# Old states and neighbour sums stored cell by cell: a spiral scan, self-attention twice, a spiral scan, on 8 NeuronCores

## The chip, the cores and the metric

The kernel runs on the eight cores of one Trainium2 chip (two dies of four cores). The batch of 64 images is cut into eight parts, so each core works on 8 images and the cores exchange nothing. The metric is the device time of the slowest core in microseconds (us). Engines are named as in the profile: PE is TensorE's matmul part and PEld its weight loads, DVE is VectorE, ACT is ScalarE, POOL is GpSimd, SP issues DMAs.

## The reference, cut to what matters

Every image is a grid of 32 x 32 cells with 128 channels each. The first and the last of four layers walk the cells in a spiral from the middle outwards. Each step reads the cell and the mean of its neighbours, as they then stand, and adds a vector to the cell. The two layers between them are self-attention over the 1,024 cells of an image.

```python
def step(g, inp):                                # layers 0 and 3
    ci, ni, nm, nc = inp
    local = g[:, ci, :]
    nb = g[:, ni, :]
    neigh = (nb * nm[None, :, None]).sum(axis=1) / nc
    u = jnp.concatenate([local, neigh], axis=-1)
    y_sc = jnp.tanh(u @ w1 + b1) @ w2 + b2       # w1: 256 x 256
    g = g.at[:, ci, :].set(local + y_sc[:, None] * w_y[None, :])
    return (g, None)

q, k, v = x @ Wq + bq, x @ Wk + bk, x @ Wv + bv  # layers 1 and 2, per image
attn = jax.nn.softmax(jnp.einsum('bnd,bmd->bnm', q, k), axis=-1)
out = gamma * jnp.einsum('bnm,bmc->bnc', attn, v) + x   # gamma 1 in layer 2
```

## The kernel before, in words

**Layout.** Channels lie on the 128 partitions. Three buffers of 32 KB per partition hold a float32 word for every image and cell: `state[0]`, `state[1]` and `near`, the sum of a cell's neighbours. In all three an image's 1,024 cells lie side by side, and the same cell of the next image is 4,096 bytes on. The cells are numbered so that those which are worked on together are mostly evenly spaced.

**Levels.** A scan is 1,024 dependent steps per image, but a cell needs only its neighbours. Cells are put into 123 levels (0 to 122) so that all cells of a level can be done at once, for all 8 images. A level has 17 cells at first, 11 at level 32, 8 at 56, 4 at 88 and 1 at the end, so its operations are 136 down to 8 columns wide. Levels are taken by twos into batches for the part of the matmuls that doesn't depend on the last steps.

**One level on the engines.** PE multiplies `hidden` (the tanh's output, columns side by side) with `w2` (line 1300, two matmuls, one per half of the hidden units). DVE adds the result to what is ready for the next level (lines 917 and 919), ACT takes the tanh (line 1154), one instruction per half, and PE does the next level's line 1300. Meanwhile DVE adds the step to the new states (line 970), POOL adds the changed states to `near` of later cells (line 743, the late sums), and PE multiplies the old states with `w1_own` in one level and the neighbour sums with `w1_sum` in the next, for a batch of two levels (line 1267, the products). The operand of these is read cell by cell, images innermost. Where a batch has two runs of evenly spaced cells (up to level 55) a level has four such matmuls, later two. DVE scales the finished products into `ready` on every second level (line 933). A float32 matmul appears as two records of PE in the trace. The tail of the last ring has its own products, 248 columns wide (line 1289), in levels 86 and 89.

**Idle matmuls.** At the end of a level PE runs bfloat16 matmuls of 512 columns whose result is not used (line 1307). `fill` sets their number from the level's width: 1 or 2 up to level 23, 2 or 3 up to 31, none from 32 to 39, mostly 1 up to 63, 2 to 4 later. They are in PE's order behind the level's products.

**Neighbour sums.** `near` starts from sums of old states (neighbours that come later) and new states (neighbours that come first, as far as known: old state plus `b2 * w_y`). Those of levels 0 to 9 are summed before the scan, by DVE and POOL (`first_sums_of`, line 625), and those of later levels by DVE in one block (`OUTER_SUMS`) and by POOL between late sums (line 769, `CHUNK_SUMS`). All go through `first_sum`, line 612, and so carry lines 620 to 623 in the profile.

**Order.** Each engine's order is written out by hand in the functions of its block, and semaphores tie them. The input is loaded image by image (line 694), ACT copies each image into the new states and adds the bias (line 1107), and the first sums run in two groups: images 0 to 4 once five copies are done, then images 5 to 7. In attention an image's output is added in place to `state[1]` in two halves (DVE, line 1053); in its second layer ACT then copies the image to `state[0]` for the second scan, and the first group's sums run beside the attention of the last two images. The second scan starts with the last copy. DMAs of SP carry rows between partitions during attention.

## Time and profile before

| | |
|---|---|
| Time, median of 3 runs | 995.1 us (993.41, 995.1, 1022.24) |
| Span of the profiled execution, slowest core | 991.0 us, 4.1 below the median run; the execution's own time is told by its span alone |
| Spans of the eight cores | 987.9 to 991.0 us |
| PE busy | 930.4 us (94%) |
| DVE busy | 631.3 us (64%) |
| ACT busy | 470.9 us (48%) |
| POOL busy | 451.4 us (46%) |
| Products, line 1267 | 155.5 us on `near`, 153.7 us on `state` |
| Steps, line 1300 | 159.8 us |
| Idle matmuls, line 1307 | 179.9 us |

The times are those of the slowest core's profile. A busy time is the union of the records of its kind, so two overlapping records count once. The first scan lies between about 22 and 303 us, attention between 303 and 717, the second scan after that. The granted clock is TensorE's, as a share of 2.4 GHz; 0.5 is the lower of its two levels, 1.2 GHz.

### The profile page before, as it was taken

To read this page: it belongs to the slowest core of one execution; us is meant where nothing else is said; L and a number is where in the kernel's file an instruction comes from. 1 tells how busy PE (TensorE), PEld (TensorE's weight loads), DVE (VectorE), ACT (ScalarE), POOL (GpSimd) and SP (SyncE) were. 2 spreads that over 40 slices of the span, in tenths; PEclk is the share of its full clock that TensorE was granted. 3 is DMA by queue.
4 is the path that set the end of the run, shared out by engine and by line. 5 is a ranking of instruction groups with operands and counts; after the bars stand their busy time and mean duration, and the time that the engine had idled before them with its cause. 6 is when DMAs were issued, how large, how long until landed. Compare 5 with 4: busy or idle time off the path is not lost.

```text
span 991.0 us, 20575 instructions; the slowest of 8 cores (987.9 to 991.0 us)
## 1 busy us (share of the span) xinstructions
PE 930.4 (94%) x4560; PEld 636.2 (64%) x4614; DVE 631.3 (64%) x2282; ACT 470.9 (48%) x1081; POOL 451.4 (46%) x1244
## 2 busy tenths in 40 slices
PE   0799999999999899999999999999889999999998
PEld 0587789877774355555554555544478779977775
DVE  0877764555656677777777777775387765455463
ACT  1422221233333588778887888886422222123332
POOL 0746563454110155555555555556565555345210
PEclk9899975699999999999999999999999996589999
DMA  8000000000001000000000000000000000001111
GB/s 197 4 3 1 1 2 1 1 2 1 2 1 22 13 13 13 13 13 13 13 13 13 13 13 13 13 13 2 1 1 2 2 1 2 1 6 28 44 44 55
DMA packets 19413, 15.07 MB, mean 15 GB/s; under 512 B 7904, under 2 KB 16096, under 8 KB 19296
## 3 DMA queue, kind: packets, MB, share of 16 engines
q1 hardware_dynamic: 17056, 13.22, 5.6%
q10 hardware_dynamic: 2240, 0.53, 0.3%
q8 instruction: 44, 0.72, 0.3%
q14 instruction: 73, 0.60, 0.2%
HBM read 5.22 MB, written 4.33 MB: 10 GB/s over the span
## 4 chain that ended last, share of the span: by engine, by line
PE 75%; POOL 7%; issue 7%; DVE 6%; ACT 2%; DMA 2%; ACTq 0%; POOLq 0%; DVEq 0%
PE psum L1267 24%; PE psum L1307 12%; PE psum L1300 12%; PE psum L1381 9%; PE psum L1349 4%; PE psum L1404 3%; POOL probs_low L776 2%; PE psum L1363 2%; PE psum L1389 2%; PE psum L1387 2%; PE psum L1386 2%; PE psum L1418 2%; DMA b2wy<-L_conv_b 2%; DVE near L623 2%; DVE ready L933 1%
## 5 line engine op out<-in xcount | busy, mean ns | idle before, releaser
L1154 ACT ACTIVATE hidden<-pre,reach 128x40 f32<-128x40 f32 (+14 forms) x488 | 144.6, 342 | 369.3 <-DVE pre L917 256.5
L743 POOL TENSOR_TENSOR near<-near,state 128x8 f32<-128x8 f32 (+4 forms) x528 | 121.0, 250 | 259.8 <-DVE state L970 253.7
L776 POOL TENSOR_TENSOR probs_low<-probs,probs_high 128x512 fp32r<-128x512 f32 x128 | 163.9, 1281 | 160.0 <-DVE probs_high L1033 157.0
L1006 DVE TENSOR_REDUCE top<-psum 128x1 f32<-128x1024 f32 x128 | 156.5, 1224 | 65.9 <-PE psum L1363 63.7
L1300 PEld LDWEIGHTS psum<-hidden,w_wide 128*128 128x128 f32 x984 | 158.5, 211 | 59.1 <-issue 41.0
L1307 PE MATMUL psum<-idle 128*128 128x512 bf16 x608 | 179.9, 395 | 9.3 <-ACT state L1107 5.7
L1300 PE MATMUL psum<-hidden,w_wide 128*128 128x40 f32 (+15 forms) x984 | 159.8, 289 | 8.3 <-ACT hidden L1154 5.4
L1267 PE MATMUL psum<-near,w_sum 128*128 128x32 f32 (+8 forms) x728 | 155.5, 362 | 4.0 <-POOL near L623 1.9
L1176 ACT ACTIVATE probs<-psum 128x512 f32<-128x512 f32 x256 | 138.5, 595 | 41.8 <-PE psum L1349 41.1
L1182 ACT ACTIVATE psum<-psum,top 128x1024 f32<-128x1024 f32 x128 | 139.4, 1089 | 38.7 <-DVE top L1006 38.7
L1267 PE MATMUL psum<-state,w_own 128*128 128x32 f32 (+8 forms) x728 | 153.7, 360 | 0.0
L1381 PE MATMUL psum<-probs,v 128*128 128x512 f32 x256 | 138.3, 622 | 2.1 <-DVE state L1053 1.8
L1267 PEld LDWEIGHTS psum<-near,w_sum 128*128 128x128 f32 x728 | 121.4, 224 | 10.2 <-issue 6.1
L1267 PEld LDWEIGHTS psum<-state,w_own 128*128 128x128 f32 x728 | 121.9, 225 | 3.3
L917 DVE TENSOR_TENSOR pre<-psum,ready 128x32 f32<-128x32 f32 (+14 forms) x476 | 84.5, 210 | 44.8 <-PE psum L1300 44.4
L933 DVE TENSOR_SCALAR ready<-psum,reach_inverse,b_inverse 128x240 f32<-128x240 f32 (+14 forms) x236 | 86.3, 407 | 38.8 <-PE psum L1267 37.4
L1307 PEld LDWEIGHTS psum<-idle 128*128 128x128 bf16 x662 | 71.0, 115 | 54.7 <-issue 16.4
L1386 PE MATMUL psum<-probs_high,v_high 128*128 128x512 f32 x128 | 102.0, 797 | 0.0
L970 DVE SCALAR_TENSOR_TENSOR state<-psum,wy_col,state 128x16 f32<-128x16 f32 (+8 forms) x400 | 99.0, 282 | 2.5 <-PE psum L1300 2.1
L919 DVE SCALAR_TENSOR_TENSOR pre<-psum,ready 128x16 f32<-128x16 f32 (+1 forms) x182 | 31.1, 172 | 76.2 <-PE psum L1300 70.7
L1033 DVE CAST probs_high<-probs 128x512 fp32r<-128x512 f32 x128 | 54.2, 424 | 36.5 <-ACT probs L1176 34.7
L623 POOL TENSOR_TENSOR near<-state,near 128x16 f32<-128x16 f32 (+29 forms) x226 | 71.4, 347 | 2.0
(106 smaller groups left out, 900.0 us busy)
## 6 DMA issues: line engine op xcount, KB each, us to landing
state<-x_cells SPq DMA_DIRECT2D x8, 512.0 KB, 11.0
kq<-kq SPq DMA_DIRECT2D x32, 128.0 KB, 2.4
y_cells<-state SPq DMA_DIRECT2D x7, 512.0 KB, 3.2
kq<-shift_row SPq DMA_DIRECT2D x64, 4.0 KB
y_cells<-state SPq DMA_DIRECT2D x2, 256.0 KB, 2.6
w_own<-L_conv_w ACTq DMA_DIRECT2D x2, 128.0 KB, 10.6
w_sum<-L_conv_w ACTq DMA_DIRECT2D x2, 128.0 KB, 11.7
shift_row<-turned SPq DMA_DIRECT2D x16, 8.0 KB, 1.3
```

The lines of the kernel that those rows point to most:

```text
L743: nc.gpsimd.tensor_tensor(target, target, by_cell(state[1 - n % 2], term, step, k), ALU.add).then_inc(late_summed, 1)
L776: nc.gpsimd.tensor_tensor(probs_low[n % 2][:], probs[u % PROBS], probs_high[n % 2][:], ALU.subtract).then_inc(probs_split, 1)
L970: ins = nc.vector.scalar_tensor_tensor(cells, rings(y_ps(lv), column, k), wy_col[n][:], cells, ALU.mult, ALU.add)
L1006: nc.vector.reduce_max(top[i % 2][:, m:m + 1], rows_ps[m % 2][:], AX_X, negate=True).then_inc(row_max, 1)
L1154: nc.scalar.activation(hidden[lv % 2][h][:, 0:wide], source[:, h, 0:wide], ACT.Tanh, scale=reach[n][:, h:h + 1]).then_inc(tanh_done, 1)
L1176: nc.scalar.activation(probs[u % PROBS], keys_ps[u % 2], ACT.Exp).then_inc(probs_ready, 1)
L1182: nc.scalar.activation(rows_ps[m % 2][:], rows_ps[m % 2][:], ACT.Exp, bias=top[i % 2][:, m:m + 1], accum_out=total[i % 2][:, m:m + 1]).the ...
L1267: mm = nc.tensor.matmul(out, weights[:, tile(h)], cells, start=source is not near and h + column == 0, stop=source is near, skip_group_che ...
L1300: mm = nc.tensor.matmul(y_ps(lv)[:, 0:wide], w2_wide[n][h][:], hidden[lv % 2][h][:, 0:wide], start=(h == 0), stop=(h == HALVES - 1))
L1307: nc.tensor.matmul(idle_ps, idle[:, 0:P], idle[:], start=True, stop=True)
L1381: nc.tensor.matmul(mix_ps, v[i % 2][:, t], probs[u % PROBS], start=(m == 0), stop=False).then_inc(mixed, 1)
L1386: nc.tensor.matmul(mix_ps, v_high[i % 2][:, t], probs_high[n % 2][:], start=False, stop=False)
```

## The change

`state[0]` and `state[1]` become `old` and `new`. `old` and `near` are stored cell by cell: the 8 images of a cell are 8 adjacent words, and the next cell is 32 bytes on. `new` stays image by image. Both scans now read `old` and write `new`; before, they changed roles. So the output is stored from `new`, and the attention's second layer reads `new` and writes its output to `old` instead of in place.

The input comes already cell by cell from the host and is loaded in 8 pieces of 128 cells, all images at once. ACT copies piece by piece, which leaves the first sums nothing to begin with before the last piece: in the first scan they wait for all 8 copies and run once for all images instead of in two groups. In the second scan the two groups stay. No matmul is added, removed or moved.

ACT at the start of its program, the copies into the new states: before

```order
L1229 DMA b2wy<-L_conv_b 128x1
L1107 ACTIVATE state<-state,b2wy 128x1024 [waits scan_weights_ready,loaded0]
L1107 ACTIVATE state<-state,b2wy 128x1024 [waits loaded1]
L1107 ACTIVATE state<-state,b2wy 128x1024 [waits loaded2]
L1107 ACTIVATE state<-state,b2wy 128x1024 [waits loaded3]
```

and after:

```order
L1254 DMA b2wy<-L_conv_b 128x1
L1138 ACTIVATE state_new<-state_old,b2wy 128x128x8 [waits scan_weights_ready,loaded0]
L1138 ACTIVATE state_new<-state_old,b2wy 128x128x8 [waits loaded1]
L1138 ACTIVATE state_new<-state_old,b2wy 128x128x8 [waits loaded2]
L1138 ACTIVATE state_new<-state_old,b2wy 128x128x8 [waits loaded3]
```

Each still has 1,024 elements per partition; they are now 128 cells of 8 images in cell order.

DVE behind its preparation of the weights, the end of the first group's sums and the start of the second's, then the outer sums: before

```order
L623 TENSOR_TENSOR near<-state,near 128x5x7 [waits first_summed_vector]
L623 TENSOR_TENSOR near<-state,near 128x5 [waits first_summed_vector]
L620 TENSOR_SCALAR near<-near 128x5x9 [waits first_summed_vector]
L620 TENSOR_SCALAR near<-near 128x5 [waits first_summed_vector]
L623 TENSOR_TENSOR near<-state 128x3x2 [waits copied]
L623 TENSOR_TENSOR near<-state 128x3x3
L623 TENSOR_TENSOR near<-state 128x3x8
L623 TENSOR_TENSOR near<-state 128x3
L623 TENSOR_TENSOR near<-state 128x3x9x9
```

and after:

```order
L651 TENSOR_TENSOR near<-state_new,near 128x56 [waits first_summed_vector]
L651 TENSOR_TENSOR near<-state_new,near 128x8 [waits first_summed_vector]
L648 TENSOR_SCALAR near<-near 128x72 [waits first_summed_vector]
L648 TENSOR_SCALAR near<-near 128x8 [waits first_summed_vector]
L651 TENSOR_TENSOR near<-state_old,state_new 128x8x128
L651 TENSOR_TENSOR near<-state_old,near 128x2x56 [waits outer_summed]
```

The second group's 22 rows are gone from this place, the outer sums follow the one pass at once, and each row has all 8 images. POOL's order changes in the same way.

The diff, without the places that only carry the new names or counts through (late sums, updates, stores, the tail, helpers that count finished sums):

```diff
@@ -381,7 +381,8 @@
-WARM_IMAGES = 5
+WARM_COPIES = 5
+PIECES = 8
 WARM = [20, 14]
...
@@ -438,6 +449,11 @@
 def job_image(i):
     return i % IMAGES
+def piece(k):
+    return slice(k * CELLS // PIECES, (k + 1) * CELLS // PIECES)
...
@@ -479,20 +495,27 @@
-    state = [sb(f"state{n}", [P, IMAGES, CELLS]) for n in range(2)]
-    near = sb("near", [P, IMAGES, CELLS])
+    old = sb("state_old", [P, CELLS, IMAGES])
+    new = sb("state_new", [P, IMAGES, CELLS])
+    near = sb("near", [P, CELLS, IMAGES])
     def image(i, cells):
-        return state[1][:, job_image(i), cells]
+        return new[:, job_image(i), cells]
+    def attended_image(i, cells):
+        return image(i, cells) if job_layer(i) < LAYERS - 1 else old[:, cells, job_image(i)]
     def by_cell(buffer, first, step, n):
-        return buffer[:, :, stride(first, step, n)].rearrange("p b n -> p n b")
+        if buffer is new:
+            return buffer[:, :, stride(first, step, n)].rearrange("p b n -> p n b")
+        return buffer[:, stride(first, step, n), :]
     def both(buffer, first, step, n):
         a = by_cell(buffer, first, step, n)
-        return bass.AP(tensor=a.tensor, offset=a.offset, ap=[a.ap[0], [1, 2], *a.ap[1:]])
+        return bass.AP(tensor=a.tensor, offset=a.offset, ap=[a.ap[0], [IMAGES, 2], *a.ap[1:]])
...
@@ -605,13 +628,18 @@
     def block_of(buffer, images, first, distance, rows, step, n):
-        a = buffer[:, images, :]
-        return bass.AP(tensor=a.tensor, offset=a.offset + first,
-                       ap=[a.ap[0], [CELLS, images.stop - images.start], [distance, rows], [step, n]])
-    def first_sum(op, n, before, kind, places, images=slice(0, IMAGES)):
-        states = {OLD_STATE: state[n % 2], NEW_STATE: state[1 - n % 2]}
+        count = images.stop - images.start
+        if buffer is new:
+            a = buffer[:, images, :]
+            return bass.AP(tensor=a.tensor, offset=a.offset + first,
+                           ap=[a.ap[0], [distance, rows], [step, n], [CELLS, count]])
+        a = buffer[:, :, images]
+        return bass.AP(tensor=a.tensor, offset=a.offset + IMAGES * first,
+                       ap=[a.ap[0], [IMAGES * distance, rows], [IMAGES * step, n], [1, count]])
+    def first_sum(op, before, kind, places, images=slice(0, IMAGES)):
+        states = {OLD_STATE: old, NEW_STATE: new}
         firsts, distances, rows, steps, k = places
...
@@ -624,15 +652,15 @@
     def first_sums_of(engine, wait_ge, op, n, group, numbers):
-        start = (n * len(GROUPS) + group) * len(FIRST_SUMS[engine])
-        wait_ge(copied, n * IMAGES + GROUPS[group].stop)
+        start = first_sum_count(engine, n, group)
+        wait_ge(copied, PIECES + GROUPS[group].stop if n > 0 else PIECES)
         for m in numbers:
             before, kind, block = FIRST_SUMS[engine][m]
             if before:
                 wait_ge(first_summed[engine], start + before)
-            first_sum(op, n, before, kind, block, GROUPS[group]).then_inc(first_summed[engine], 1)
+            first_sum(op, before, kind, block, GROUPS[group] if n > 0 else slice(0, IMAGES)).then_inc(first_summed[engine], 1)
...
@@ -690,8 +718,8 @@
         with nc.allow_non_contiguous_dma(reason="small weight columns"):
-            for b in range(IMAGES):
-                sp.dma_start(state[0][:, b, :], t["x_cells"][b]).then_inc(loaded[b], 16)
+            for k in range(PIECES):
+                sp.dma_start(old[:, piece(k), :], t["x_cells"][:, piece(k), :]).then_inc(loaded[k], 16)
             load_heads()
...
@@ -750,11 +778,11 @@
         def scan(n):
-            for group in range(n, len(GROUPS)):
+            for group in range(n, len(GROUPS) if n > 0 else 1):
                 first_sums_of("gpsimd", pool.wait_ge, nc.gpsimd, n, group, range(len(FIRST_SUMS["gpsimd"])))
             for engine in SHARES:
-                pool.wait_ge(first_summed[engine], (n + 1) * len(GROUPS) * len(FIRST_SUMS[engine]))
+                pool.wait_ge(first_summed[engine], first_sums_done(engine, n))
             for batch, levels in enumerate(BATCHES):
...
@@ -1050,7 +1078,7 @@
             if is_job(i):
                 dve.wait_ge(mixed, UNITS * i + MT * (h + 1))
-                nc.vector.scalar_tensor_tensor(image(i, half(h)), mix_ps, bv_col[job_layer(i)][:],
+                nc.vector.scalar_tensor_tensor(attended_image(i, half(h)), mix_ps, bv_col[job_layer(i)][:],
                                                image(i, half(h)), ALU.add, ALU.add).then_inc(out_ready, 1)
...
@@ -1102,24 +1130,21 @@
     def _(act):
-        def copy_state(n, b):
-            nc.scalar.activation(state[1 - n % 2][:, b, :], state[n % 2][:, b, :], ACT.Identity, bias=b2wy[n][:]
-                                 ).then_inc(copied, 1)
         def copy_loaded():
             act.wait_ge(scan_weights_ready, 2 + HALVES)
-            for b in range(IMAGES):
-                act.wait_ge(loaded[b], 16)
-                copy_state(0, b)
+            for k in range(PIECES):
+                act.wait_ge(loaded[k], 16)
+                nc.scalar.activation(new[:, :, piece(k)].rearrange("p b n -> p n b"), old[:, piece(k), :],
+                                     ACT.Identity, bias=b2wy[0][:]).then_inc(copied, 1)
         def copy_attended(i):
             if is_job(i) and job_layer(i) == LAYERS - 1:
                 act.wait_ge(scan_weights_ready, SCANS * (2 + HALVES))
                 act.wait_ge(out_ready, 2 * i + 2)
-                copy_state(1, job_image(i))
+                b = job_image(i)
+                nc.scalar.activation(new[:, b, :], old[:, :, b], ACT.Identity, bias=b2wy[1][:]).then_inc(copied, 1)
...
@@ -1271,7 +1296,7 @@
             positive(pe, ready_done, HALVES * (n * len(BATCHES) + batch - 2))
-            products(n, batch, w1_own[n], state[n % 2])
+            products(n, batch, w1_own[n], old)
...
@@ -1308,14 +1333,14 @@
         def scan(n):
-            pe.wait_ge(copied, n * IMAGES + WARM_IMAGES)
+            pe.wait_ge(copied, n * PIECES + WARM_COPIES)
             idle_products(WARM[n])
-            pe.wait_ge(copied, (n + 1) * IMAGES)
+            pe.wait_ge(copied, PIECES if n == 0 else PIECES + IMAGES)
             for batch in range(3):
                 own_products(n, batch)
             for engine in SHARES:
-                pe.wait_ge(first_summed[engine], (n + 1) * len(GROUPS) * len(FIRST_SUMS[engine]))
+                pe.wait_ge(first_summed[engine], first_sums_done(engine, n))
             for batch in range(2):
...
@@ -1495,10 +1520,10 @@
-    x = arrays.pop("x").reshape(BATCH, CELLS, P)[:, GRID, :].transpose(0, 2, 1)
+    x = arrays.pop("x").reshape(CORES, IMAGES, CELLS, P)[:, :, GRID, :].transpose(0, 3, 2, 1)
     for n in ("L0_conv_b2", "L3_conv_b2", "L1_conv_gamma"):
         arrays[n] = arrays[n].reshape(1, 1)
-    in_maps = [arrays | {"x_cells": np.ascontiguousarray(x[core * IMAGES:(core + 1) * IMAGES])} for core in range(CORES)]
+    in_maps = [arrays | {"x_cells": np.ascontiguousarray(x[core])} for core in range(CORES)]
     nc = build_program({n: a.shape for n, a in in_maps[0].items()})
...
```

## Rows read from the trace of the kernel before

**Rows 1.** Page: clock granted to TensorE in 40 slices of the span, in tenths

```profile
PEclk9899975699999999999999999999999996589999
```

**Rows 2.** Stretches, six of the first scan, one of attention: length, busy of PE, PEld, DVE, ACT, POOL; granted clock

```profile
49.81:106.63 56.82, 56.42 (x304) 45.84 (x308) 41.69 (x209) 14.93 (x44) 28.27 (x97) 1.00 0.01 2
106.63:127.23 20.60, 20.24 (x120) 16.31 (x121) 13.81 (x72) 5.21 (x16) 12.65 (x42) 1.00 0.00 1
127.23:137.74 10.51, 9.79 (x61) 8.58 (x60) 6.50 (x33) 3.13 (x10) 7.51 (x29) 0.99 0.02 4
137.74:189.28 51.54, 50.65 (x225) 48.85 (x228) 25.42 (x136) 10.91 (x36) 20.06 (x82) 0.50 0.00 1
189.28:205.72 16.44, 15.40 (x82) 11.69 (x82) 9.81 (x49) 5.24 (x19) 8.40 (x35) 1.00 0.01 1
205.72:273.72 68.00, 66.91 (x423) 51.47 (x433) 41.87 (x270) 23.03 (x83) 24.49 (x97) 1.00 0.01 2
340.00:716.00 376.00, 364.39 (x1443) 187.16 (x1441) 267.84 (x397) 293.27 (x540) 206.49 (x328) 1.00 0.05 12
```

**Rows 3.** Timeline, PE, levels 1 and 2: start us, us, instruction, count

```profile
46.52 1.20 PE L1300 MATMUL psum<-hidden,w_wide 128*128 128x128 f32 x4 [0.33 <-ACT hidden L1154]
...
49.81 0.60 PE L1300 MATMUL psum<-hidden,w_wide 128*128 128x128 f32 x4
50.25 1.96 PE L1267 MATMUL psum<-near,w_sum 128*128 128x112 f32 x8
52.04 0.61 PE L1307 MATMUL psum<-idle 128*128 128x512 bf16 x2
52.49 0.61 PE L1300 MATMUL psum<-hidden,w_wide 128*128 128x128 f32 x4
```

**Rows 4.** Timeline, PE: products of one run; tail products

```profile
193.53 1.12 PE L1267 MATMUL psum<-state,w_own 128*128 128x128 f32 x4
...
248.71 1.86 PE L1289 MATMUL psum<-near,w_sum 128*128 128x248 f32 x4
```

**Rows 5.** Timeline, DVE and ACT, from level 2's products to level 5's tanh

```profile
52.33 1.00 DVE L933 TENSOR_SCALAR ready<-psum,reach_inverse,b_inverse 128x256 f32<-128x256 f32 x2 [0.34 <-PE psum L1267]
...
55.89 0.18 DVE L919 SCALAR_TENSOR_TENSOR pre<-psum,ready 128x16 f32<-128x16 f32 x1 [0.86 <-PE psum L1300]
...
56.79 0.69 ACT L1154 ACTIVATE hidden<-pre,reach 128x128 f32<-128x128 f32 x2 [1.69 <-DVE pre L917]
```

**Rows 6.** Timeline, DVE, ACT and PE, a level at the lower clock

```profile
158.62 0.23 DVE L917 TENSOR_TENSOR pre<-psum,ready 128x72 f32<-128x72 f32 x1 [1.98 <-PE psum L1300]
...
159.03 0.61 ACT L1154 ACTIVATE hidden<-pre,reach 128x80 f32<-128x80 f32 x2 [2.40 <-DVE pre L919]
...
160.55 0.98 PE L1300 MATMUL psum<-hidden,w_wide 128*128 128x80 f32 x4 [0.22 <-issue]
```

**Rows 7.** Groups by form: count, busy us, mean ns of one, idle before

```profile
L743 POOL TENSOR_TENSOR near<-near,state 128x8 f32<-128x8 f32 x200 | 41.9, 218 | 68.3 <-DVE state L970 62.8 <-POOL near L743 0.7 <-issue 0.3
L743 POOL TENSOR_TENSOR near<-near,state 128x40 f32<-128x40 f32 x24 | 8.0, 334 | 18.1 <-DVE state L970 18.1
L623 POOL TENSOR_TENSOR near<-state 128x1536 f32<-128x1536 f32 x2 | 6.0, 2993 | 0.0
L970 DVE SCALAR_TENSOR_TENSOR state<-psum,wy_col,state 128x8 f32<-128x8 f32 x46 | 10.3, 225 | 2.1 <-PE psum L1300 2.1
L970 DVE SCALAR_TENSOR_TENSOR state<-psum,wy_col,state 128x72 f32<-128x72 f32 x64 | 21.8, 340 | 0.0
```

**Rows 8.** Timeline, start: ACT's copies, DVE's outer sums

```profile
22.70 8.42 ACT L1107 ACTIVATE state<-state,b2wy 128x1024 f32<-128x1024 f32 x8
...
37.24 1.21 DVE L623 TENSOR_TENSOR near<-state 128x1024 f32<-128x1024 f32 x1
38.55 6.60 DVE L623 TENSOR_TENSOR near<-state,near 128x112 f32<-128x112 f32 x21
```

**Rows 9.** Timeline, attention: an output's first half and the next mix

```profile
568.15 0.75 DVE L1053 SCALAR_TENSOR_TENSOR state<-psum,bv_col,state 128x512 f32<-128x512 f32 x1 [0.19 <-PE psum L1389]
...
569.26 1.10 PE L1381 MATMUL psum<-probs,v 128*128 128x512 f32 x2
```

20 lines of the change are left out of this document (12 added, 8 removed).

## The prediction, made before the changed kernel ran

> **What bounds the kernel now.** I read in this order: the page's clock line, busy time by stretch of the first scan, then the instructions of a few levels. A level is everything from one pair of step matmuls (line 1300) to the next; the first six stretches of [rows 2] begin and end at such starts and hold, in order, levels 2 to 23, 24 to 31, 32 to 36, 37 to 54, 55 to 63 and 64 to 103.
>
> In these stretches TensorE is busy for 97% to 99% of the time (56.42 of 56.82 us in the first), in the third and fifth for 93% and 94%, VectorE for 62% to 73% up to level 36, GpSimd for 50% to 71% [rows 2]. So TensorE sets the end of the scans. One level shows why [rows 3]: four step records on `hidden`, whose cells lie side by side, take (0.60 - 0.275) / 3 = 0.11 us from start to start at 128 columns (about 0.275 us is the last one's own modelled length); the eight product records on `near` are over 1.79 us after they began (50.25 to 52.04), 0.22 us each, although they have only 112 and 144 columns. The single run of [rows 4], 128 columns again, gives (1.12 - 0.44) / 3 = 0.23 us against the steps' 0.11. Same engine, type and width: only the operand differs, one 4-byte word per 4,096 bytes.
>
> The granted clock is 1.0 but for the fourth stretch, where it is 0.50, the lower of the two levels (1.2 GHz) [rows 1, 2]; both scans have such a dip. TensorE had been 93% busy in the ten microseconds before it fell, in levels that have no idle matmuls.
>
> **The matmuls.** From here on products read 8 adjacent words per cell. I price a record at the steps' 0.11 us, 0.12 for 144 columns. A level of the first stretch then costs TensorE 0.44 (steps) + 8 x 0.115 + 0.45 (the two idle matmuls, 52.04 to 52.49) = 1.8 us instead of 2.68. What ends it next is the loop through the other engines [rows 5]: VectorE starts the terms at 55.89, the second tanh ends at 56.79 + 0.69 = 57.48, and 0.5 us later the second half's matmuls are complete (I allow 0.15 to hand over and 0.37 for two records), 0.1 more for VectorE to see it: 2.2 us. On alternate levels VectorE also takes the products (line 933, 1.00 us) and starts its next terms late: terms (0.9, to the tanh's start), two or three updates of 0.34 that overlap (0.6), take and an early term (0.2) make 2.7 us in a row. A pair of levels costs about 2.2 + 2.6 = 4.8, 2.37 a level as widths fall, against 2.58 now (56.82 / 22): **-4.6 us**. By the same pairing:
>
> - levels 24 to 31: 2.57 to 2.2, **-3.0**;
> - 32 to 36: 2.10 to 1.85, **-1.3**;
> - 55 to 63: 16.44 / 9 = 1.83 to 1.73, **-0.9**; 64 to 103: the two blocks of four tail records go from (1.86 - 0.60) / 3 = 0.42 us [rows 4] to twice the 0.11 for nearly twice the columns, -1.7, the rest gives 0.03 a level, for the loop already sets most of them, **-2.9** in all;
> - 104 to 122: **0**. The runs are 32 columns or fewer and four idle matmuls fill the level.
> - 37 to 54, 51.54 us now, has two outcomes. With the clock at 1.0, terms start at 158.62, the second tanh ends at 159.64 [rows 6] and the loop closes at 1.63 + 0.1; with a take of 0.8 on alternate levels 1.82 a level, 32.8 in all, **-18.8**. With the clock at 0.5 the steps, contiguous already, run (0.98 - 0.42) / 3 = 0.19 to 0.21 us a record; products cannot be below that and stand at 0.23: **-2.8**.
>
> Per scan that is 31.5 or 15.5 us, for both scans **-63 or -31**.
>
> **Which clock.** The fall came after five levels at 2.10 us without idle matmuls; in levels 55 to 63, 1.83 us each and mostly with one idle matmul, it came back and stayed. Levels 32 to 39 would now run at 1.85. That lies between the two, nearer the stretch that held. I take the clock as held, little better than even.
>
> **What gets dearer.** `new` stays image by image, so sums that read it in cell order now step 4,096 bytes at every element, where they read runs. Prices [rows 7]: on GpSimd an addition with all three operands hopping costs (334 - 218) / 32 = 3.6 ns an element, one in runs 2993 / 1536 = 1.95; on VectorE an update that hops (340 - 225) / 64 = 1.8, runs 1.21 us / 1,024 = 1.2 [rows 8]. One hopping operand of three lies between; I take 2.8 and 1.8.
>
> - *Start.* The eight copies take 1.05 us each [rows 8]; each will now write 1,024 scattered words. No row shows ScalarE doing that. Bounds: nothing, or the whole difference that GpSimd shows, 1.65 ns x 1,024 = 1.7 us each. I take VectorE's 0.6 ns, the nearer engine, 0.6 us each: +5. The first sums no longer begin with the fifth copy (22.70 + 5 x 1.05, some 28.1), but after the eighth. VectorE's two passes (to 37.24, 9.1 us, then the outer sums, 7.9, to 38.55 + 6.60) become one and the outer sums. 24 instructions at about 0.11 us go away (-2.6), 1,864 + 1,928 elements, by the program's tables, hop at 0.6 ns (+2.3), and they begin 3 + 5 us later. Level 1 starts **8** later; 1 comes back in it: **+7** (bounds 1 and 15).
> - *Attention.* The last eight images' outputs (line 1053) are written 32 bytes apart: 512 elements, 0.750 us now. Bounds: nothing, or GpSimd's 1.65 ns, +0.85. I take 0.6 ns, +0.3. TensorE starts the next mix 0.36 us after the output's end [rows 9] and I count 0.25 of that as hand-over, so some 0.2 us shows on each of eight first halves: +1.6, with the seven hidden copies (ScalarE is busy 293.27 of 376.00 us in attention, the last row of [rows 2], so it has slack) **+2**, upper bound 10.
> - *Between attention and scan 1* the last output, its copy and VectorE's sums, a chain that ends with the same outer sums, grow by 0.3 + 0.6 + 0.5 + 1.2, less 1 of level 1: **+2** (0 to 6).
> - *GpSimd in the scans.* Some 7,000 elements of the chunk sums per scan, by the same tables, read `new`: +0.9 ns each, +6; the 264 late sums, whose target is now in runs, give 2 back. It idles 29% of the time at the worst [rows 2], but products wait for its last late sum, so about half of +4 shows, and half again for the long instructions (1,536 elements, 3.0 to 4.3 us): **+3 per scan, +6** (0 to 25).
>
> Cover: the products' slowness hides GpSimd's late sums today; with it gone, a late sum is what PE waits for next. The load moves the same 4 KB rows in as many DMAs, and copies wait for weights until 22.70, not for x: nothing.
>
> The Trainium skill, GPSIMD Engine Reference, Performance pitfalls, says that a read with steps over 8 bytes costs Q7 kernels about 2.9 cycles an element where 1.9 is usual. By that half-again the chunk sums would go from 1.95 to 2.9 ns, 0.1 above my value, and the sum would be 1.5 us longer.
>
> Its Vector Engine (DVE) Microarchitecture Reference, Rate slope and fixed cost, puts a destination that steps 24 words at every element at 2.5 ns a column against 1.05. The attention outputs would grow by 0.74 us instead of 0.3 and that term would be +7, not +2. No run here shows such a step.
>
> **Sum.** Costs 7 + 2 + 2 + 6 = 17. Held clock: -63 + 17 = -46, a span of 945. Fallen clock: -31 + 17 = -14, 977. The profiled span is 991.0, the median of the runs 995.1, so 4.1 lies around it: **949** and **981 us**.
>
> **Rivals.**
> 1. *The clock falls as before* in levels 37 to 54. For: no idle matmuls are added, and TensorE now waits in levels where it was busy. Against: each level is shorter for the same matmuls, and busy time alone did not hold the clock. 981 us.
> 2. *In between*: it falls in one scan only, or comes back sooner. 960 to 972.
> 3. *Slower*: the late sums become the bound in levels 2 to 31. GpSimd is busy for half to two thirds of the time there; if the new reads cost the full 1.65 ns more and come in front of late sums, products and steps wait and TensorE drops to 1.2 GHz there too. Level 1, at the lower clock, takes 3.29 us (46.52 to 49.81) [rows 3] against 2.58: 30 levels x 0.7 = 21 per scan above today, +42, plus costs 17 + 20 and less some 15 gained elsewhere: +64, about 1,059. It decides once GpSimd's work per pair of levels passes their 4.8 us; it is 12.65 / 4 = 3.2 now in levels 24 to 31 and under 4 by my prices.
> 4. *Products don't speed up*: their pace is set by something other than the stride. Costs alone remain: 1,012. [rows 3, 4] speak against it.
>
> **Chances.** Held 0.55; fallen 0.25; between 0.1; rival 3 0.04; rival 4 or costs near their upper bounds 0.06. A measurement of this kernel tells about 2%, 20 us, from no change. Faster: the held case, the between case and a small part of the fallen one, 0.68. Slower 0.06, same 0.26. The likeliest case alone spans 933 to 968 (start term 1 to 15, pairs of levels 0.1 us either way over 53 levels); with the fallen case the range is 930 to 990.
>
> **What would show it.** Product records at 0.11 to 0.12 us; granted clock 1.0 over levels 37 to 54; first level 1 some 8 us later; VectorE over 80% busy in levels 2 to 31; line 1053 in two lengths, 0.75 and about 1.05. The prediction is wrong if the product records stay at 0.2 us, if the dips are still there, or if waits of products for GpSimd come to more than 10 us.

## The result and the profile after

The changed kernel took **1,002.5 us** (median), the kernel before 993.8 us in the same rounds: a ratio of **1.0078, 95% interval 1.0057 to 1.0100**. That is 0.8% slower, where the forecast called 949 us the likeliest and 930 to 990 the range; differences under 2% are called the same here. Disturbed runs are left out of every ratio.

The first view to open is the one of the cores, since the page shows the slowest alone. Its columns are the span and the mean granted clock of each core of the profiled execution:

```profile
core 0: 1000.5 us, clock 0.939
core 1: 997.3 us, clock 0.942
core 2: 964.3 us, clock 0.977
core 3: 997.9 us, clock 0.940
core 4: 1000.8 us, clock 0.939
```

Core 2 did the same work 36 us sooner, at a higher mean clock; seven cores set the result. (In four of the five executions one to three of the cores stood at 957 to 965 us, and not always the same ones.) The page's clock line and the stretches of core 4 show where. The stretches begin and end at the same levels as the first six of [rows 2], in their order, but that levels 64 to 103 are cut at level 93, and levels 104 to 121 stand behind them; the columns are those of [rows 2].

```profile
PEclk9988999998555999999999999999898999999999
```

```profile
58.93:114.57 55.64, 49.24 (x303) 38.73 (x309) 40.64 (x211) 14.92 (x45) 28.52 (x96) 0.94 0.01 2
114.57:134.52 19.95, 17.35 (x119) 14.21 (x122) 13.88 (x73) 5.33 (x17) 13.56 (x41) 1.00 0.01 2
134.52:143.88 9.36, 7.99 (x61) 7.25 (x60) 6.41 (x33) 3.13 (x10) 7.04 (x27) 1.00 0.01 4
143.88:180.99 37.11, 33.27 (x225) 29.51 (x228) 25.28 (x137) 10.85 (x36) 19.33 (x84) 0.91 0.01 2
180.99:195.86 14.87, 12.16 (x81) 9.13 (x82) 9.32 (x49) 5.28 (x19) 8.18 (x37) 1.00 0.01 1
195.86:245.91 50.05, 47.48 (x305) 34.49 (x312) 30.38 (x194) 17.18 (x61) 20.09 (x82) 0.98 0.01 2
245.91:277.22 31.31, 30.65 (x120) 24.25 (x121) 10.89 (x76) 5.88 (x22) 3.30 (x15) 0.50 0.00 1
277.22:329.09 51.87, 51.21 (x194) 35.97 (x196) 14.15 (x104) 9.11 (x36) 1.99 (x10) 0.53 0.00 1
```

Levels 37 to 54, 51.54 us at clock 0.50 before, take 37.11 us at 0.91: the old fall of some 50 us is gone, in both scans (what is left in the first is 6.8 us at the lower clock, in levels 51 to 54). But levels 93 to 121 run at the lower level (1.2 GHz), 31.31 + 51.87 = 83.18 us. On core 2 the same levels show what they take at the upper one:

```profile
244.57:291.03 46.46, 45.91 (x312) 32.95 (x318) 24.63 (x183) 15.06 (x59) 5.53 (x26) 1.00 0.00 1
```

So the **new fall of the clock costs 83.18 - 46.46 = 36.7 us**, in the first scan alone. Without it the span would be 1000.8 - 36.7 = 964.1 us, close to core 2's 964.3.

The products did become fast. The timeline of TensorE in level 2, to be read beside [rows 3]:

```profile
59.52 1.10 PE L1292 MATMUL psum<-near,w_sum 128*128 128x112 f32 x8
60.46 0.59 PE L1332 MATMUL psum<-idle 128*128 128x512 bf16 x2
```

Eight product records take 60.46 - 59.52 = 0.94 us, 0.118 each, where they took 0.22. (The Trainium skill, SBUF — State Buffer, in the section on Door 1, the DMA port swizzle, says that accesses which share a 16-byte line run at full bandwidth and each new line costs; by that rule, one word per 4,096 bytes is the slow case and eight adjacent words a fast one. The trace agrees, with 0.22 and 0.118 us.)

The ledger, change in us of the slowest core, from the starts of the same levels in both traces:

| Stretch | forecast | scan 0 | scan 1 |
|---|---|---|---|
| start, to level 0 | +8 | +9.3 | |
| levels 0, 1 | -1 | -0.2 | +0.4 |
| 2 to 23 | -4.6 | -1.2 | -3.2 |
| 24 to 31 | -3.0 | -0.6 | +1.0 |
| 32 to 36 | -1.3 | -1.2 | -1.7 |
| 37 to 54 | -18.8 (clock held) | -14.4 | -16.6 |
| 55 to 63 | -0.9 | -1.6 | -1.4 |
| 64 to 103 | -2.9 | **+13.4** | -2.7 |
| 104 to 121 | 0 | **+22.6** | -0.2 |
| GpSimd's dearer sums | +3 a scan | in the rows above | |
| attention | +2 | +6.0 | |
| last output to scan 1 | +3, less 1 | +1.9 | |

Three more things stand out in the trace after. Just ahead of the fall, TensorE waits in level 90 of the first scan:

```profile
239.94 0.81 PE L1332 MATMUL psum<-idle 128*128 128x512 bf16 x3
242.04 0.60 PE L1325 MATMUL psum<-hidden,w_wide 128*128 128x32 f32 x4 [1.29 <-ACT hidden L1179]
...
244.63 1.49 PE L1332 MATMUL psum<-idle 128*128 128x512 bf16 x3
```

It has nothing for 1.29 us; three idle matmuls took 0.81 us at 239.94 and take 1.49 at 244.63, where the clock falls. VectorE's timeline says why: from 237.80 on it makes 28 small copies of attention's tables in one row, and level 91's terms come only behind them:

```profile
237.80 0.14 DVE L936 COPY kq_low<-low_rows_k 64x1 f32<-64x1 f32 x1
...
241.11 0.14 DVE L941 COPY kq_bias<-bk_rows 64x1 f32<-64x1 f32 x1
241.29 0.29 DVE L945 TENSOR_TENSOR pre<-psum,ready 128x32 f32<-128x32 f32 x2
```

These copies stand in the kernel before too. There the four tail products of level 89 held TensorE for 1.69 us (from 248.71 in [rows 4] to 250.40), and it waited 0.49 us in level 90:

```profile
250.40 0.83 PE L1307 MATMUL psum<-idle 128*128 128x512 bf16 x3
...
253.26 0.60 PE L1300 MATMUL psum<-hidden,w_wide 128*128 128x32 f32 x4 [0.49 <-ACT hidden L1154]
```

After the change they hold it for 0.89 us, so that 0.8 us of cover is gone:

```profile
237.56 1.06 PE L1314 MATMUL psum<-near,w_sum 128*128 128x248 f32 x4
238.45 0.81 PE L1332 MATMUL psum<-idle 128*128 128x512 bf16 x3
```

The wait alone doesn't tell which core falls. Core 2, which kept its clock, waited as long at the same place:

```profile
241.39 0.60 PE L1325 MATMUL psum<-hidden,w_wide 128*128 128x32 f32 x4 [1.30 <-ACT hidden L1179]
```

And in level 10 GpSimd's late sums stand behind one long chunk sum (73.93 to 80.15) and TensorE waits 2.14 us for them:

```profile
73.93 6.22 POOL L651 TENSOR_TENSOR near<-state_old,state_new 128x1536 f32<-128x1536 f32 x5
...
80.47 0.57 POOL L771 TENSOR_TENSOR near<-near,state_new 128x8 f32<-128x8 f32 x3
```

```profile
81.18 2.15 PE L1292 MATMUL psum<-near,w_sum 128*128 128x96 f32 x8 [2.14 <-POOL near L771]
```

This wait is longer than the one in level 90, and yet the clock of core 4 was at the lower level for 6.8 us there (from 80.5) and for 81.9 us behind level 90 (from 244.4). On cores 0, 1 and 2, which waited as long in level 10, it did not fall there at all. Over the whole span the products wait 8.6 + 4.7 = 13.3 us for the two lines of late sums (us in total, times, longest), where it was 1.8 us before:

```profile
PE psum L1292 <- POOL near L771: 8.6, 4, 2.4
PE psum L1292 <- POOL near L778: 4.7, 21, 0.5
```

Last, the eight copies at the start take 14.60 us together, 8.42 before [rows 8]:

```profile
23.13 14.60 ACT L1138 ACTIVATE state_new<-state_old,b2wy 128x1024 f32<-128x1024 f32 x8
```

### The profile page after: what moved, and what is told of

Same layout as the page of the kernel before. It is cut to its first block, busy times and chain, and to the rows that moved or that the text cites. A ratio compares the mean times of both kernels' runs of the same rounds, so it can differ in the third digit from the quotient of the medians.

```text
span 1000.8 us, 20495 instructions; the slowest of 8 cores (964.3 to 1000.8 us)
## 1 busy us (share of the span) xinstructions
PE 893.3 (89%) x4560; PEld 585.3 (58%) x4614; DVE 634.9 (63%) x2258; ACT 485.7 (49%) x1081; POOL 449.1 (45%) x1224
## 4 chain that ended last, share of the span: by engine, by line
PE 63%; DVE 13%; issue 10%; POOL 7%; ACT 4%; DMA 2%; DVEq 0%; ACTq 0%; POOLq 0%
PE psum L1332 11%; PE psum L1292 11%; PE psum L1325 11%; PE psum L1406 10%; PE psum L1374 4%; PE psum L1429 3%; PE psum L1443 2%; PE psum L1414 2%; PE psum L1388 2%; PE psum L1412 2%; PE psum L1411 2%; DVE pre L945 2%; DVE ready L961 2%; POOL near L651 2%; DVE state_new L998 2%
## 5 line engine op out<-in xcount | busy, mean ns | idle before, releaser
L771 POOL TENSOR_TENSOR near<-near,state_new 128x8 f32<-128x8 f32 (+4 forms) x528 | 111.3, 230 | 244.5 <-DVE state_new L998 238.9
L1325 PEld LDWEIGHTS psum<-hidden,w_wide 128*128 128x128 f32 x984 | 155.4, 209 | 103.2 <-issue 95.3
L1332 PE MATMUL psum<-idle 128*128 128x512 bf16 x608 | 196.6, 428 | 14.3 <-ACT state_new L1138 9.6
L1325 PE MATMUL psum<-hidden,w_wide 128*128 128x40 f32 (+15 forms) x984 | 165.5, 292 | 27.7 <-ACT hidden L1179 24.0
L1292 PE MATMUL psum<-near,w_sum 128*128 128x32 f32 (+8 forms) x728 | 118.1, 302 | 21.9 <-POOL near L771 8.6
L1292 PEld LDWEIGHTS psum<-near,w_sum 128*128 128x128 f32 x728 | 102.2, 211 | 27.8 <-issue 26.6
L1292 PE MATMUL psum<-state_old,w_own 128*128 128x32 f32 (+8 forms) x728 | 112.6, 293 | 0.0
L998 DVE SCALAR_TENSOR_TENSOR state_new<-psum,wy_col,state_new 128x16 f32<-128x16 f32 (+8 forms) x400 | 98.8, 282 | 2.3 <-PE psum L1325 2.1
L1292 PEld LDWEIGHTS psum<-state_old,w_own 128*128 128x128 f32 x728 | 99.6, 206 | 0.3
L1061 DVE CAST probs_high<-probs 128x512 fp32r<-128x512 f32 x128 | 54.5, 426 | 39.6 <-ACT probs L1201 38.8
L1374 PE MATMUL psum<-kq 64*128 64x512 f32 x256 | 66.7, 500 | 0.6 <-ACT probs L1201 0.6
```

What stands on the lines that cost most here:

```text
L771: nc.gpsimd.tensor_tensor(target, target, by_cell(new, term, step, k), ALU.add).then_inc(late_summed, 1)
L998: ins = nc.vector.scalar_tensor_tensor(cells, rings(y_ps(lv), column, k), wy_col[n][:], cells, ALU.mult, ALU.add)
L1292: mm = nc.tensor.matmul(out, weights[:, tile(h)], cells, start=source is not near and h + column == 0, stop=source is near, skip_group_che ...
L1325: mm = nc.tensor.matmul(y_ps(lv)[:, 0:wide], w2_wide[n][h][:], hidden[lv % 2][h][:, 0:wide], start=(h == 0), stop=(h == HALVES - 1))
L1332: nc.tensor.matmul(idle_ps, idle[:, 0:P], idle[:], start=True, stop=True)
```

## The experiments

The theories: **waits**: a stretch in which TensorE stands idle, where it was covered before, brings the clock down, and the place is VectorE's row of copies; **thin levels**: the clock falls because narrow levels hold too little work. And for the rest, **long sums** (single long instructions of GpSimd hold up its late sums) against GpSimd's total work.

### The fall at level 93

**e1_spread_heads.** The 28 copies in four parts, at levels 90, 93, 96 and 99:

```diff
-        heads_at = dict(zip(range(70, 94, 4), (prepare_heads, mark_rows, join_rows, place_biases, add_ones, join_heads)))
+        heads_at = dict(zip(range(70, 90, 4), (prepare_heads, mark_rows, join_rows, place_biases, add_ones)))
+        heads_at |= {90 + 6 * h + 3 * g: join_heads(h, g) for h in range(2) for g in range(2)}
...
```

> The changed kernel, but VectorE's 28 small copies of attention's tables, which it makes in one row behind level 90's terms of the first scan, are spread over levels 90, 93, 96 and 99, seven at a time. Theory 'wait': in the changed kernel TensorE stood idle for 1.29 us in level 90 because the next terms queued behind these copies, and the clock fell right after that wait for 82 us; the fall costs 36.7 us by the stretches of levels 93 to 122 (83.2 us at the lower clock against 46.5 on the one core that kept the clock). Expected: no long stretch at clock 0.5 in the first scan, a span near 964, some 966 us in all, ratio to the kernel before 0.972. Rival 'thin levels': the clock falls because these narrow levels hold too little work now that the products are short; the wait is only a coincidence. Expected then: the fall comes all the same, within some levels of 93, and the time stays at 1,001 to 1,003.

Measured: **964.1 us**, ratio 0.9707 (0.9692 to 0.9721), every core at 955.3 to 962.7 in all four runs. Its clock line, and level 90 (the last row is level 91):

```profile
PEclk9989999899999999999999999999899999999999
```

```profile
239.15 0.81 PE L1334 MATMUL psum<-idle 128*128 128x512 bf16 x3
239.79 0.53 PE L1327 MATMUL psum<-hidden,w_wide 128*128 128x32 f32 x4
```

The wait of level 90 is gone, and so is the fall. Not every wait is: where the second quarter of the copies stands, TensorE waits 0.71 us, on all eight cores, and the clock stays up:

```profile
245.26 0.61 PE L1327 MATMUL psum<-hidden,w_wide 128*128 128x40 f32 x4 [0.71 <-ACT hidden L1181]
```

Moving 28 tiny instructions is worth 38 us, and turns the change from 0.8% slower to 2.9% faster.

**e2_fill_wait.** The copies stay, and TensorE gets work for the wait:

```diff
-                idle_products(fill(lv))
+                idle_products(fill(lv) + (6 if n == 0 and lv == 90 else 0))
```

> The changed kernel, with six more idle matmuls (0.216 us each, 1.3 us) in level 90 of the first scan, where TensorE waited for 1.29 us; VectorE's copies stay in one row. Theory 'wait': the engine no longer stands idle there, the clock holds, levels 86 to 93 take as long as on the core that kept the clock (14.1 us), 966 us in all. Rival 'thin levels': 1,001 to 1,003 as before. A third reading, that the late terms themselves and not TensorE's idle time upset what follows, would let the first experiment (copies spread) hold the clock and this one not.

Measured: **963.7 us**, ratio 0.9701 (0.9687 to 0.9716). The idle matmuls where the wait was, then levels 86 to 92 and 93 to 121 of its slowest core:

```profile
240.11 2.11 PE L1332 MATMUL psum<-idle 128*128 128x512 bf16 x9
```

```profile
231.26:245.33 14.07, 13.96 (x90) 10.26 (x92) 8.88 (x64) 4.78 (x17) 2.12 (x10) 1.00 0.01 2
245.33:291.77 46.44, 45.95 (x313) 32.95 (x318) 24.62 (x183) 15.05 (x59) 5.53 (x26) 1.00 0.01 2
```

Levels 86 to 92 take 14.07 us (14.14 on core 2 of the changed kernel), so the terms still come late, and the clock holds. That rules out the third reading (the late terms themselves). It also rules out thin levels as a cause by themselves: in both experiments they are as thin as in the changed kernel. What is shown is that without TensorE's idle stretch in level 90 the fall doesn't come. Two things are not shown: what makes a core keep its clock in spite of the wait, as core 2 did, and why this fall lasted 81.9 us when the one behind the longer wait in level 10 lasted 6.8. What TensorE has to do in the levels behind a wait may bear on that second question; no run varies it.

**e3_before_filled.** The same thought for the kernel before and its own fall:

```diff
-                idle_products(fill(lv))
+                idle_products(fill(lv) + (2 if 32 <= lv < 40 else 0))
```

> The kernel before the change, with two more idle matmuls in each of levels 32 to 39, which had none. It asks how much of the changed kernel's gain in levels 37 to 55 (51.5 to about 35 us) is the clock's and how much the faster products'. If idle matmuls hold the clock: levels 32 to 36 get up to 5 x 0.43 = 2.1 us longer, levels 37 to 55 take 18 x some 2.15 = 39 us instead of 51.5, so about -10 us in each scan, 974 us, ratio 0.98. If they do not: the dips at levels 37 to 54 stay, the added matmuls cost 8 x 0.43 to 0.8 us per scan, 999 to 1,004 us.

Measured: **968.0 us**, ratio 0.9746 (0.9730 to 0.9762). Levels 32 to 36 and 37 to 54 of its slowest core:

```profile
126.71:137.77 11.06, 11.06 (x71) 9.62 (x70) 6.74 (x34) 3.15 (x10) 7.95 (x31) 1.00 0.01 4
137.77:177.26 39.49, 38.71 (x235) 34.45 (x233) 25.21 (x136) 10.98 (x36) 19.50 (x79) 0.91 0.01 1
```

39.49 us (39 expected) instead of 51.54; the time was expected at 974 us. TensorE is busy for all 11.06 us of levels 32 to 36, where it was busy for 9.79 of 10.51 [rows 2]. Sixteen idle matmuls a scan give the old layout 25 of the 29 us that the new one has over it in e1: most of what looks like the gain of the cell order in levels 37 to 54 (51.54 to 37.11 us) is the clock's (51.54 to 39.49).

**e9_near_only.** The kernel before with the neighbour sums alone in cell order:

```diff
-    near = sb("near", [P, IMAGES, CELLS])
+    near = sb("near", [P, CELLS, IMAGES])
...
```

> The kernel before the change with the neighbour sums alone stored cell by cell; the old states, the load, the copies and the attention outputs stay as they were. Half of the product records (those on the sums) then take 0.115 to 0.12 us, the other half stay at 0.22 to 0.25. If TensorE's records set the levels, a pair of levels before 32 gets 8 x 0.1 = 0.8 us shorter (2 x 2.6 to 4.4), -10 us a scan, less the sums' dearer reads (up to 6 a scan). If the clock falls behind waits of TensorE, which are rarer here than in the changed kernel since half of the slow records remain, the falls of levels 37 to 54 are the open question: gone, some 965 to 975; still there, 980 to 990. The start, where both operands of the sums now hop, may grow by 1 to 4 us; attention takes 412.7 as before.

Measured: 1,002.8 to 1,012.4 us in the four runs compared, ratio **1.0104** (1.0084 to 1.0125), which is slower than either end expected. Levels 37 to 54 and levels 93 to 121 of the first scan, on core 0:

```profile
142.50:177.53 35.03, 32.91 (x225) 29.04 (x228) 25.39 (x137) 10.86 (x36) 19.86 (x82) 1.00 0.01 2
244.08:325.33 81.25, 79.91 (x312) 58.66 (x317) 25.19 (x180) 14.98 (x58) 5.29 (x25) 0.54 0.00 1
```

On this core and five others the old fall is gone with half of the products still slow; two cores of this execution still have it, one in both scans and one in the second. The new fall is there again on all eight (81.25 us for 46.5), at the same row of copies. I had thought of the fall of levels 37 to 54 only, the same blind spot as in the prediction. The rest is GpSimd: with both operands hopping the 1,536-element sum takes 5.56 us (4.22 in the changed kernel, 2.99 before), and levels 10 and 11 take 9.3 us and 28 and 29 take 10.4 and 10.1, in both scans.

### GpSimd's long sums

**e4_split_sums.** On top of e1, sums cut and dealt out by elements:

```diff
-        ops += [(before, kinds, block) for kinds, *block in blocks(turn)]
+        ops += [(before, kinds, b) for kinds, *block in blocks(turn) for b in (shorter(block) if cut else [block])]
...
-            slots[mine[n * len(mine) // len(CHUNK_SUMS[chunk])]].append((chunk, n))
+            slots[mine[sum(works[:n]) * len(mine) // sum(works)]].append((chunk, n))
```

> The first experiment's kernel, with GpSimd's chunk sums of more than 512 elements cut into pieces of at most 512 (1,536 into four of 384, 1,216 into four of 304) and dealt out to the levels by their elements, not by their number. Theory 'long sums': the 1,536-element sum (4.2 us) and the 1,216-element one (3.4 us) each keep late sums waiting, and levels 10 to 12 (6.7 to 9.1 us) and 28 to 30 (6.3 to 9.9) would take 4.6 each without: 2.1 to 4.5 and 1.7 to 5.3 us in each scan, 8 to 15 us in both, with four more instructions per scan at about 0.1 us. Expected: 952 to 958 us. Rival 'GpSimd's sum total': it is the work per pair of levels and not the length of single instructions; then the waits only move to other levels, and the gain is under 3 us.

Measured: 963.6 us, ratio 0.9697 (0.9681 to 0.9713), no gain by that number. By the cores it is another picture: 946.0 to 950.8 on seven, 963.2 on one. Levels 10 and 11 take 4.66 us and 28 and 29 take 4.38 (4.67 and 4.32 in the second scan), where e1 had 6.67 and 7.92 (6.69 and 8.38). So "long sums" holds, to the 4.6 us expected. GpSimd around level 10:

```profile
72.71 3.47 POOL L663 TENSOR_TENSOR near<-state_old,state_new 128x384 f32<-128x384 f32 x3
76.14 0.38 POOL L783 TENSOR_TENSOR near<-near,state_new 128x8 f32<-128x8 f32 x2
77.20 0.22 POOL L783 TENSOR_TENSOR near<-near,state_new 128x16 f32<-128x16 f32 x1 [0.68 <-DVE state_new L1011]
```

The time was lost to a third fall. Core 5 in levels 37 to 54, and TensorE's wait just ahead of level 38, one of several like it:

```profile
136.46:185.78 49.32, 47.52 (x229) 44.53 (x228) 25.75 (x137) 10.91 (x36) 21.58 (x88) 0.58 0.00 1
```

```profile
138.46 0.69 PE L1339 MATMUL psum<-hidden,w_wide 128*128 128x88 f32 x4 [0.50 <-ACT hidden L1193]
```

One to four cores had it in each of the four runs, seven of 32 in all, and the slowest core is the time. The waits don't tell them apart: core 0 has the same one and kept its clock there.

```profile
138.34 0.68 PE L1339 MATMUL psum<-hidden,w_wide 128*128 128x88 f32 x4 [0.49 <-ACT hidden L1193]
```

**e5_split_filled.** Idle matmuls where TensorE now waits:

```diff
-                idle_products(fill(lv))
+                idle_products(fill(lv) + (2 if 32 <= lv < 40 and lv % 2 else 1 if 32 <= lv < 52 else 0))
```

> The kernel with spread copies and split chunk sums, with idle matmuls also in levels 32 to 51: two in the odd levels 33 to 39, one more than now in each other one. In the kernel without them seven cores took 946.0 to 950.8 us, and one 963.2, because its clock fell at 144.0 us, in level 40 of the first scan, for 41 us. Theory 'waits': TensorE waited there twice per pair of levels without any idle matmul (about 0.5 and 0.2 us) and then 0.45 us more behind VectorE's preparation of the second scan; idle matmuls in that slack hold the clock on all cores and cost at most 0.1 us a level. Expected: all cores at 946 to 951, some 953 us in all. Rival: the falls come to single cores by chance wherever the work is; one core in some of the runs is still 12 us late, 958 to 964.

Measured: ratio **0.9592** (0.9571 to 0.9612); the runs compared took 952.4 and 953.1 us, with all cores at 944.7 to 951.5, so none had the fall of levels 37 to 54, as expected. Nor did any core in the four runs each of the two kernels built on it, e8 and e6 (938.8 to 949.1 us). That filling these waits removes the fall is shown; what picks the cores that fall is not.

**e8_side_tasks.** VectorE's other work for later stages, one instruction at a level (TensorE's matmul for the reach moves from level 45 to 59 with it):

```diff
-                if n == 0 and lv == 40:
-                    prepare_scan(1)
-                if n == 0 and lv == 50:
-                    take_reach(1)
+                if n == 0 and 54 <= lv < 58:
+                    prepare_scan(1, [lv - 54])
+                if n == 0 and 62 <= lv < 68:
+                    take_reach(1, [lv - 62])
...
```

> As e5_split_filled, but what VectorE does in the first scan for later parts is spread one instruction at a level: the second scan's weights (levels 54 to 57, not all in 40), its reach (62 to 67, not all in 50), attention's 28 table copies (90 to 117). The first scan takes 37.1 to 37.4 us for levels 37 to 55 and 18.9 for 93 to 104, the second 34.1 and 17.0. If these tasks are the difference: -3 and -2, some 4 to 5 us. If the difference is the brief fall of the clock in level 50 to 53 by chance, or the waits only move, under 2 us.

Measured: **950.2 us**, ratio 0.9568 (0.9551 to 0.9585). Levels 37 to 54 go from 35.47 to 34.17 us and 93 to 103 from 18.92 to 17.42: 2.8 us together, less than the 4 to 5 expected, since e5's idle matmuls had taken part of the first already.

### Start and attention

**e6_shared_start.** On top of e8, ScalarE makes five of the eight start copies and VectorE three:

```diff
-            for k in range(PIECES):
+            for k in range(ACT_PIECES):
...
+        for k in range(ACT_PIECES, PIECES):
+            nc.vector.tensor_scalar(new[:, :, piece(k)].rearrange("p b n -> p n b"), old[:, piece(k), :],
+                                    b2wy[0][:], None, ALU.add).then_inc(vector_copied, 1)
...
```

> As e8_side_tasks, but of the eight copies ahead of the first scan ScalarE makes five and VectorE three. In the changed kernel ScalarE's take 1.98 us each instead of 1.05 and the first sums begin after the eighth. If these copies alone hold the start, they end after 5 x 1.98 = 9.9 us instead of 15.9, and the first step comes 5 to 6 us earlier: 945 us. If x's arrival or TensorE holds it, less than 2 us. VectorE's three copies also show what its 1,024 hopping writes cost, between 1.2 and 1.95 us.

Measured: **946.6 us**, ratio **0.9527** (0.9513 to 0.9542), the fastest kernel of this study. The copies, on ScalarE in the changed kernel and on VectorE here:

```profile
L1138 ACT ACTIVATE state_new<-state_old,b2wy x8: 1967/1984/2019, 23.1 to 35.7; 128x1024 f32<-128x1024 f32 x8
```

```profile
L1152 DVE TENSOR_SCALAR state_new<-state_old,b2wy 128x1024 f32<-128x1024 f32 x3 | 3.5, 1309 | 0.0
```

The first step comes 7.3 us sooner (44.74 instead of 52.07), but levels 0 and 1 then take 9.9 us instead of 6.5, since VectorE's outer sums stand ahead of level 1's terms: 4 us are left, 3.6 in the medians, less than expected. Behind the copies, it is VectorE that holds level 1.

**e7_output_in_runs.** On top of e5, outputs written in runs, turned by ScalarE:

```diff
...
-                nc.scalar.activation(new[:, b, :], old[:, :, b], ACT.Identity, bias=b2wy[1][:]).then_inc(copied, 1)
+                nc.scalar.copy(old[:, :, b], new[:, b, :]).then_inc(turned_cells, 1)
+                act.wait_ge(turned_cells, b + 1)
+                nc.scalar.activation(new[:, b, :], new[:, b, :], ACT.Identity, bias=b2wy[1][:]).then_inc(copied, 1)
```

> As e5_split_filled, but the last eight attention outputs are written in place, image by image, by VectorE (0.75 us instead of 1.19), and ScalarE turns each image into cell order in a copy of its own before it adds the bias in place. In the changed kernel a job of the second layer took 24.43 us against 23.57 before, 5.9 us in all. If that is VectorE's longer output alone: 23.57 again, -5.9, and behind the last output one more ScalarE instruction (about 1.15 us, less 0.4 for the shorter output), -5 in all. If it is ScalarE's copy (2.28 us instead of 1.15) that delays the exponentials, ScalarE now has more to do (about 3.3 us an image) and the jobs get longer, 24.5 to 25.5 us each, 0 to +8 in all.

Measured: 964.7 us, ratio 0.9713 (0.9695 to 0.9731), 12 us worse than e5, at the rival's end and past it: jobs of 27.15 us, attention 431.2 instead of 420.1. (A job is one image's pass through one layer of attention.) ScalarE's groups over two jobs (busy us, mean ns):

```profile
L1161 ACT COPY state_old<-state_new 128x1024 f32<-128x1024 f32 x2 | 4.4, 2200 | 0.0
...
L1163 ACT ACTIVATE state_new<-state_new,b2wy 128x1024 f32<-128x1024 f32 x2 | 2.3, 1150 | 0.2
```

**e10_pool_turns.** On top of e8, GpSimd turns seven images instead:

```diff
+                nc.gpsimd.tensor_copy(old[:, tile(m), b], new[:, b, tile(m)]).then_inc(turned_cells, 1)
...
+                if i < JOBS - 1:
+                    act.wait_ge(turned_cells, MT * (b + 1))
...
```

> As e8_side_tasks, but seven of the last eight attention outputs are written in place, image by image, by VectorE, GpSimd turns each into cell order in eight pieces of 128 cells, and ScalarE adds the bias in place; the last image goes as in the changed kernel. With ScalarE turning them (e7_output_in_runs) the second layer's jobs grew from 24.4 to 27.15 us, so ScalarE's time does bear on a job. Theory: the job's length in the changed kernel (24.43 against 23.57) comes from VectorE's hopping output (0.75 to 1.19 us) and ScalarE's hopping copy (1.15 to 2.28), and returns to 23.6 if GpSimd takes the turn in its idle half: -5 us, 945. Rival: GpSimd's eight pieces (some 0.35 us each) delay the low halves of the probabilities that TensorE waits for; then 24.5 or more a job, 950 to 955.

Measured: 969.9 us, ratio 0.9764 (0.9743 to 0.9786): worse again, attention 439.9 us. Neither theory named what happened. I had placed the wait for GpSimd's last piece in ScalarE's row of exponentials:

```profile
ACT state_new L1184 <- POOL state_old L816: 12.2, 4, 3.1
```

Four waits of some 3 us in 100 us. This version says nothing about what a turn on GpSimd costs when nobody waits for it.

**e11_all.** e6 and e10 together:

> All of them together: spread copies, split sums, idle matmuls in levels 32 to 51, side tasks one a level, start copies shared, GpSimd turning the last images. If the gains add: 950.2 - 5.5 - 5 = 940 us. If the turn on GpSimd does not pay, 945 to 950.

Measured: 969.6 us, ratio 0.9757 (0.9733 to 0.9781), outside both branches: e10's loss once more, and of the gain at the start 0.2 us is left in the medians.

**e12_output_unturned.** On top of e6, the kernel leaves out the cell order of the last outputs, so its second scan lacks attention:

```diff
-        return image(i, cells) if job_layer(i) < LAYERS - 1 else old[:, cells, job_image(i)]
+        return image(i, cells)
```

> As e6_shared_start, but the last eight attention outputs are written in place, image by image (0.75 us), and nothing turns them: ScalarE's copy of 2.28 us still reads the cells of the first old states, so the second scan works on states that lack attention; only the times are of interest. It asks which of the two longer instructions makes a job of the second layer 24.4 to 24.5 us long instead of 23.6. If VectorE's hopping output (2 x 0.44 = 0.88 us, just the difference) is it, the jobs take 23.6 again and attention is 5 us shorter than in e6_shared_start. If ScalarE's copy (1.13 us more in an engine that is busy 77% of the time) is it, they stay at 24.4. If both share it, between the two.

Measured: 945.2 us in two runs, ratio 0.952 (0.9455 to 0.9585). Outputs and copies, the first in a window of the last layer, the second of all images:

```profile
L1108 DVE SCALAR_TENSOR_TENSOR state_new<-psum,bv_col,state_new 128x512 f32<-128x512 f32 x5 | 3.8, 750 | 0.9 <-PE psum L1448 0.9
```

```profile
L1179 ACT ACTIVATE state_new<-state_old,b2wy x8: 2145/2298/2320, 543.9 to 698.5; 128x1024 f32<-128x1024 f32 x8
```

With the output back at 0.75 us and the copy at 2.3, three of the four jobs in question still take 24.41 to 24.45 us and the first 25.13 (23.57 before), attention 419.4 instead of 419.9. So it is not VectorE's output that lengthens a job. That leaves **ScalarE's copy**, and two traces agree: in e7, with ScalarE's copies of an image at 2.20 + 1.15 us instead of 2.28, the jobs grew by 2.7 us more, and in 100 us of the changed kernel's second layer (four jobs) VectorE waits 7.4 us for ScalarE's exponentials where it waited 4.7 before, 0.7 us more a job. No run shortened the copy alone.

## Why the prediction was wrong, step by step

- **Products faster: right.** 0.118 us a record, 0.11 to 0.12 forecast. Levels 2 to 9 took 2.42 us each, 2.37 forecast for levels 2 to 23. What ends a level then is the loop through the other engines, as forecast, though VectorE was busy for 73% and 70% of levels 2 to 31 and not for over 80%.
- **Which clock: the failed step.** It asked whether the clock would be held in levels 37 to 54 and priced two outcomes there. It was held there, in both scans (-14.4 and -16.6 us for -18.8). Its reason, the time of a level between two others, was luck, though: in e4 levels 32 to 36 take 9.37 us, as in the changed kernel (9.36), and yet seven cores of 32 fell. And nowhere did it ask where else the clock could now fall, although its first rival said that TensorE would wait in levels where it was busy. "104 to 122: 0" and "64 to 103: -2.9" rested on a clock of 1.0 that the trace of before had shown in those levels for a TensorE whose longest wait was 0.49 us; now it waited 1.29. The cost is 36.7 us, and e1 and e2, without that wait, get 38.5 and 38.8 back. No rival had it: rival 2 priced falls between the two outcomes of one place, and its bound, rival 1's 981 us, was the end of that thought.
- **GpSimd: price right, exposure wrong.** A sum with one hopping operand of two took (4216 - 2993) / 1536 = 0.80 ns more an element (0.9 forecast). "About half shows", +3 a scan, missed that late sums come behind a long instruction that began before them: levels 10, 11, 28 and 29 took 6.68 + 8.34 us in the second scan and 4.67 + 4.32 with the sums cut (e4), 6.0 us for the 3 forecast. The prediction had named waits of products for GpSimd over 10 us as a sign of being wrong: they came to 13.3 us. (The estimate from the Trainium skill, GPSIMD Engine Reference, Performance pitfalls, was 2.9 ns an element in place of 1.95; measured were 4216 / 1536 = 2.74, nearer to it than to no change.)
- **Start: +9.3 for +8.** The eight copies took 14.60 us for 8.42, so 0.77 us more each, not 0.6: +6.2 for +5, which is the difference. (1.05 us is the spacing of the copies before; one lasts 1.13. The 1.98 us after is how long one lasts; they are 1.83 apart.)
- **Attention: +6.0 for +2, and by the wrong engine.** I took ScalarE's copies as hidden, since it was busy 78% of the time, and charged VectorE's output. The output grew by 0.44 us (0.3 forecast), but e12 shows it to be worth half a microsecond of attention; the copy, 1.15 to 2.28 us, is what is left for nearly all of it. The Trainium skill's row for a destination that steps 24 words (Vector Engine (DVE) Microarchitecture Reference, Measured stream behaviour on trn2) gave an estimate of 0.74 us more for the output; the step here is 8 words, and 0.44 was measured. (By the prediction's own working, 0.74 less 0.11, eight times, that page would make the term about 5 us, not 7.) A busy share under 100% is not slack for one long instruction between others that are due.
- **Last output to scan 1: +1.9, and +0.4 in levels 0 and 1, for +2.** Right.
- **The sum.** With the clock held the kernel takes 964.1 us (e1), 15 more than the 949 forecast: the start with levels 0 and 1 is 2 us over, attention 4, levels 2 to 31 with their chunk sums 5, levels 37 to 54 7 (in the first scan a shorter fall, 6.8 us on core 4, is part of that), less 2.5 for a misreading: the 4.1 us "around the span" set one execution's span against another's time. Within one execution the time lies 1.5 to 1.8 us above the slowest core's span, for both kernels. 964.1 would have lain within the range; the fall at level 93 put it outside.
